# The last tile of an expert layer, worked in two halves of its columns

**Profile.** One profiled execution on the slowest core, in us unless ns is written; L12 is line 12 of the kernel. 1 busy time (PEld: TensorE's weight loads), 2 busy tenths in 40 slices (PEclk: granted clock), 3 DMA queues, 4 the chain that ended last, 5 costly groups with the idle time before them and its releaser, 6 DMA issues.

```text
span 314.4 us, 6679 instructions
## 1 busy us (share of the span) xinstructions
PE 306.6 (98%) x2344; PEld 268.8 (86%) x2344; DVE 239.5 (76%) x562; ACT 189.7 (60%) x493; POOL 106.8 (34%) x230
## 2 busy tenths in 40 slices
PE   8889999999999999999999999999999999999995
PEld 8668799989999998888787878887778789999994
DVE  3898787994487998898856886878785475978763
ACT  2579676523425355668874698687765562767641
POOL 1263211030010452696775668354556001000000
PEclk9969999999999999999999999999999999999999
DMA  7999794000000300317777573174536200000001
GB/s 185 241 325 294 254 323 137 0 4 0 2 0 2 83 2 1 137 78 204 200 195 211 140 229 102 57 211 146 187 115 188 69 0 1 19 18 19 17 33 35
DMA packets 26479, 35.06 MB, mean 112 GB/s; under 512 B 7116, under 2 KB 20877, under 8 KB 26318
## 3 DMA queue, kind: packets, MB, share of 16 engines
q1 hardware_dynamic: 26446, 34.63, 36.7%
HBM read 25.19 MB, written 9.44 MB: 110 GB/s over the span
## 4 chain that ended last, share of the span: by engine, by line
PE 88%; DVE 4%; DMA 3%; POOL 2%; SPq 1%; issue 1%; ACT 1%; DVEq 0%; POOLq 0%
PE bank L1519 33%; PE bank L1753 9%; PE bank L1673 9%; PE bank L1743 8%; PE bank L1710 8%; PE bank L1723 4%; PE bank L1806 4%; DMA stage<-in_wgu 3%; PE bank L1633 2%; PE bank L1543 2%; PE bank L1809 2%; POOL P L509 2%; PE bank L1793 2%; PE bank L1610 1%; PE bank L1596 1%
## 5 line engine op out<-in xcount | busy, mean ns | idle before, releaser
L509 POOL TENSOR_SCALAR P<-P,rowrcp 128x256 f32<-128x256 f32 x128 | 59.9, 487 | 43.9 <-DVE rowrcp L1172 43.0
L707 ACT ACTIVATE P<-bank,negmax 128x256 f32<-128x256 f32 x128 | 59.0, 478 | 21.1 <-DVE negmax L1176 10.5
L1176 DVE TENSOR_REDUCE negmax<-bank 128x4 f32<-128x1024 f32 x32 | 38.5, 1210 | 4.0 <-PE bank L1710 3.9
L1519 PE MATMUL bank<-XH,WH 128*128 128x256 f32 x128 | 38.2, 298 | 0.0
L1519 PE MATMUL bank<-XL,WH 128*128 128x256 f32 x128 | 36.1, 282 | 0.0
L1519 PE MATMUL bank<-XH,WL 128*128 128x256 f32 x128 | 36.1, 282 | 0.0
L1743 PE MATMUL bank<-PT,KVN 128*64 128x256 f32 x256 | 31.2, 385 | 0.0
L1753 PE MATMUL bank<-NN,ctx 128*128 128x256 f32 x128 | 29.3, 383 | 0.0
L1673 PE MATMUL bank<-wd,hb 128*128 128x256 f32 x128 | 28.8, 381 | 0.0
L1753 PEld LDWEIGHTS bank<-NN,ctx 128*128 128x128 f32 x128 | 23.8, 190 | 3.6
L1673 PEld LDWEIGHTS bank<-wd,hb 128*128 128x128 f32 x128 | 23.9, 190 | 3.5 <-issue 0.4
(11 more groups left out here) (149 smaller groups left out, 790.2 us busy)
## 6 DMA issues: line engine op xcount, KB each, us to landing
spill_area<-T SPq DMA_DIRECT2D x16, 512.0 KB, 2.8
PT<-spill_area SPq DMA_DIRECT2D x64, 128.0 KB, 3.0
stage<-in_wgu SPq DMA_DIRECT2D x4, 512.0 KB, 9.8
woT<-in_woT SPq DMA_DIRECT2D x4, 512.0 KB, 8.8
wq<-in_wq SPq DMA_DIRECT2D x4, 512.0 KB, 10.5
kcqT<-in_kcqT SPq DMA_DIRECT2D x4, 384.0 KB, 11.0
stageM<-in_gup SPq DMA_DIRECT2D x16, 96.0 KB, 2.7
X<-in_x SPq DMA_DIRECT2D x4, 256.0 KB, 4.2
```

What stands on the lines that cost most here:

```text
L509: last = pool.tensor_scalar(at, at, rowrcp[:, u % 4, h:h + 1], 1.0, ALU.mult, ALU.mult)
L707: last = act.activation(Pb[1][:, h, :] if u % 2 else Pb[0][:, :, :, h, :], at, ACT.Exp, bias=negmax[:, u % 4, h:h + 1], accum_out=rowsum[: ...
L1176: dve.tensor_reduce(negmax[:, u % 4, :], bank[:, 2 * (u % 2):2 * (u % 2) + 2, :].rearrange("p a (h s) -> p (a h) s", h=2), AX.X, ALU.max, ...
L1519: last = pe.matmul(dst, a, m, start=(n == 0), stop=(n == 3 * len(pairs) - 1))
```

**Old kernel.**

| what | before |
|---|---|
| median of three launches | 317.93 us (316.21, 317.93, 318.44) |
| the profiled launch, its own time | 316.16 us |
| its span in the trace | 314.4 us |
| TensorE busy (PE) | 306.6 us, 98% of the span |
| VectorE busy (DVE) | 239.5 us, 76% |
| ScalarE busy (ACT) | 189.7 us, 60% |
| GpSimd busy (POOL) | 106.8 us, 34% |
| share of TensorE in the chain that ended last | 88% |

**Computes.**

```python
gu = gate_up_proj[dominant_experts]          # 8 groups
dn = down_proj[dominant_experts]
h = jnp.einsum('th,goh->tgo', x, gu)
gate, up = jnp.split(h, 2, axis=-1)
act = jax.nn.silu(gate) * up                 # 8 x 96 = 768 columns
y = jnp.einsum('tgi,ghi->tgh', act, dn)
out = jnp.einsum('tg,tgh->th', w_tg, y)      # weighted by the router
x = x + out
```

**Patch.** For the last tile alone, each step is done in two halves of 384 columns, which are three chunks each. VectorE signals when the first four groups are weighted; TensorE transposes the first three chunks between the high and the low products of tile 6; eviction, rest and down products each wait for their half.

```diff
+LAST = 7
...
+        m_first = sem("m_first")
...
@@ at_high(t)
-                act.activation(actT[t % 2][:].rearrange("p (a c) s -> p a (c s)", a=2),
-                               bank[:, 2 * (t % 2):2 * (t % 2) + 2, 0:384], ACT.Copy).then_inc(at_out, 1)
+                if t < LAST:
+                    act.activation(actT[t % 2][:].rearrange("p (a c) s -> p a (c s)", a=2),
+                                   bank[:, 2 * (t % 2):2 * (t % 2) + 2, 0:384], ACT.Copy).then_inc(at_out, 1)
+                    return
+                for a in range(2):
+                    if a:
+                        act.wait_ge(at_ready, t + 2)
+                    act.activation(actT[t % 2][:, 3 * a:3 * a + 3, :].rearrange("p c s -> p (c s)"),
+                                   bank[:, 2 * (t % 2) + a, 0:384], ACT.Copy).then_inc(at_out, 1)
@@ at_low(t)
+                for a in range(2):
+                    if a:
+                        dve.wait_ge(at_out, t + 2)
+                    dve.tensor_tensor(aTL[t % 2][:, 3 * a:3 * a + 3, :].rearrange("p c s -> p (c s)"),
+                                      bank[:, 2 * (t % 2) + a, 0:384],
+                                      f32(actT[t % 2][:, 3 * a:3 * a + 3, :]).rearrange("p c s -> p (c s)"), ALU.subtract).then_inc(at_lo, 1)
@@ weighted(t)
+                    if t == LAST and g == NG // 2 - 1:
+                        last.then_inc(m_first, 1)
                 last.then_inc(m_act, 1)
@@ act_transpose(t)
-            def act_transpose(t):
-                pe.wait_ge(m_act, t + 1)
-                for c in range(6):
+            def transpose_chunks(t, chunks):
+                for c in chunks:
                     last = pe.transpose(bank[:, 2 * (t % 2) + c // 3, (c % 3) * P:(c % 3 + 1) * P],
                                         actb[t % 2][:, c * P:(c + 1) * P], ident[:, :])
                 last.then_inc(at_ready, 1)
+
+            def act_transpose(t):
+                pe.wait_ge(m_act, t + 1)
+                transpose_chunks(t, range(3 if t == LAST else 0, 6))
@@ moe_down(t)
                 for c in range(6):
+                    if t == LAST and c == 3:
+                        pe.wait_ge(at_out, t + 2)
                     for w in (dnH, dnL):
                         pe.matmul(bank[:, 6, 0:D], actT[t % 2][:, c, :], w[:, c, :], start=(c == 0 and w is dnH), stop=False)
+                if t == LAST - 1:
+                    pe.wait_ge(m_first, 1)
+                    transpose_chunks(LAST, range(3))
                 pe.wait_ge(at_lo, t + 1)
                 for c in range(6):
+                    if t == LAST and c == 3:
+                        pe.wait_ge(at_lo, t + 2)
                     last = pe.matmul(bank[:, 6, 0:D], aTL[t % 2][:, c, :], dnH[:, c, :], start=False, stop=(c == 5))
                 last.then_inc(dn_ready, 1)
```

**After the run.** Change in run time: -0.27%.

| what | before | after |
|---|---|---|
| median of 22 launches each | 317.37 us (316.21 to 318.59) | 316.35 us (315.74 to 318.55) |
| ratio of the times | 1 | 0.9973, 95% interval 0.9961 to 0.9985 |
| span of the profiled launch | 314.4 us | 314.0 us |
| TensorE busy | 306.6 us | 306.5 us |
| share of TensorE in the chain that ended last | 88% | 90% |

0.27% of 317.37 us is 0.86 us, with an interval of 0.48 to 1.24 us; the quotient of the two medians alone would be 0.9968. The page after, read beside the one before, shows no work saved: each engine is busy for the same time to within 0.6 us, and the halves are one instruction more each on VectorE and ScalarE.

The account below looks back on a forecast made before the run. TensorE was taken to set the end, idle 0.87 us behind one whole eviction; releasing the last down product at 308.63 in place of 309.38 gains 0.75 us of 318, giving 317.2 us, range 315.4 to 318.3.

Parts of the forecast that it names:

- half an eviction: Last tile, ScalarE: each half eviction takes half of 0.82 us; the first runs under tile 6's low products.
- the last wait: Last tile's down product: released by tile 6's add freeing the accumulator, at 308.63 in place of 309.38, gaining 0.75 us.
- The step from the add to TensorE: Handoff from tile 6's add on VectorE to the last tile's down product on TensorE: 0.04 us.
- Half a rest: Last tile, VectorE: two rests, half of 0.96 us each, follow the add and end near 309.6, before the low products.
- the second eviction: Last tile, ScalarE: half of 0.82 us, ending near 308.95 under the first six high products, so nothing waits.
- The way to the other side: Last tile: halves cost nearly as much as wholes, eating most of the gain; median among the higher launches, 318.4 us.

**Why the prediction was right, and where its terms were off.**

**Main cause.** The kernel became 0.27% faster (0.86 us, interval 0.48 to 1.24) because TensorE no longer stands still behind one eviction of all six chunks of the last tile. Before, six transposes (0.73 us) and the 0.82 us eviction on ScalarE lay one behind the other between the down products of tile 6 and of tile 7, the last, and TensorE was idle for 0.90 us. (A down product is twelve products with the rounded high part, then six with the rest; they are called high and low products here.) After the change it is idle for 0.28 us. The stage from the start of tile 6's down product to the start of the closing add shrank from 6.21 to 5.51 us, and nothing else in the kernel was changed.

**Which part pays.** In the prediction's working three of the last tile's transposes go ahead of tile 6's low products, so that the first half eviction runs under those products. The runs say that halving is what pays, and that the pull ahead is hardly needed. With the halved eviction, rest and down product alone, and no transposes pulled ahead, the stage lasted 5.56 us, a gain of 0.65 of the 0.70 us, because the down product starts after three transposes and half an eviction. With the three transposes pulled ahead alone, and a whole eviction, it lasted 6.16 us, a gain of 0.05 us. The prediction's own terms could have shown this: half of the six transposes (0.37 us) and half of the eviction (0.41) make an estimated 0.78 us without any pull, no less than the 0.75 forecast with it. Both shares rest on the trace of one launch each. The launches agree with no gain from the pull alone (ratio 0.9995, interval 0.9978 to 1.0012); for the halves alone they leave it open (0.9996, 0.9969 to 1.0024).

**What releases the down product.** The prediction said that the add of tile 6, which frees the shared accumulator, would be the last wait, since the pulled transposes delay that add by 0.37 us. It was: the add starts 2.51 us behind tile 6's down product in place of 2.18, a delay of 0.33 us, it stands in the chain after the change, and with a second accumulator for tile 7 the stage fell further, to 5.11 us. So the pull ahead is worth little as long as the accumulator is shared: it hides the first eviction but pushes back the add, and the down product starts 3.08 us behind tile 6's (308.98 - 305.90) with the pull and 3.11 us (309.79 - 306.68) without it. The second accumulator in turn should need the pull: without it the add had ended at 309.28, before the half eviction released the down product at 309.79. A second accumulator without the pull was not run.

**The sum.** 0.75 us were forecast for the stage and 0.70 measured. Three terms were off. The step from the add to TensorE was put at 0.04 us and took 0.14. Half an eviction was put at half of 0.82, 0.41 us, and took 0.49. Half a rest (VectorE's value minus the rounded high part) was put at 0.48 us and took 0.55; the two, which overlap a little, took 1.07. The eviction and the rests cost nothing, because both had slack: the second eviction ended at 309.23, inside the first six high products, and the rests at 309.82, before the low products at 310.49. The 0.10 us of the handoff lay on the path, and so did 0.02 us by which the add was longer in the chain. In return the low products ended and released the add 0.04 us sooner than forecast, and the twelve high products took 1.67 us in place of 1.70; what is left is the 0.05 us.

The Trainium skill, "ScalarE: Activation LUTs", section "What ACT_TABLE_LOAD costs", gives an activation with immediate scale and bias 186 ns + 0.833 ns per column, by which 384 columns come to an estimated 506 ns and 768 to 826. The trace agrees to within 0.02 us, with 0.49 and 0.81 us. An eviction of 384 columns took 0.49 us and one of 768 took 0.81; by estimate that leaves some 0.17 us fixed, by which an eviction cut in two is longer in sum, unless the two overlap: back to back, in the kernel without the pull, they took 0.87 us together.

**The predicted time.** 317.2 us was forecast and 316.35 measured, inside the range of 315.4 to 318.3. Most of the 0.85 us between them is the base: the forecast subtracted from a median of three launches, 317.93 us, and that of 22 is 317.37. The rest lies in the gain, 1.02 us between the two medians against 0.75; the stage in the trace shows 0.70, inside the interval of the ratio. That the time fell inside the range says little for the mechanism: no gain at all, 317.37 us, lies inside it too. What bears the mechanism out is the stage and the chain.

**The way to the other side.** Against its own forecast the prediction set half instructions that cost nearly as much as whole ones and so eat the gain. That did not come about: a half eviction took 0.49 of 0.81 us and its surplus was hidden. Nor would it have cost what the prediction said. With 0.81 us for each half the second eviction, which started at 308.74, would by estimate have ended at 309.55, still before the seventh high product, the first that needs it, at 309.77. The other part of that case, that the median lands among the higher launches, didn't happen over 22 launches; its 318.4 us lay above the prediction's own range.

**What to carry to other kernels.**

Where the last piece of work goes through a chain of engines with nothing left to fill the waits, cutting that piece in two pays by the part of each stage that the next one no longer waits for; here it was half the transposes and half the eviction, 0.65 of 0.70 us. Before moving a producer ahead of other work on the same engine, see who waits for that other work: here the pushed-back products fed an add that frees a shared accumulator, which turned the won time into a wait, and a second bank gave another 0.40 us in the trace. When a gain is smaller than the scatter of launches, read it in the trace from a mark just ahead of the change, and let the launches only confirm that it isn't contradicted.

**What the runs showed of the hardware.**

From ScalarE's eviction to TensorE's next product the chain shows 0.04 us (in the kernel before, with the halves alone and with the pull alone), and from VectorE's add 0.14 us in the kernel after. The releasing engine alone doesn't account for the 0.10 us more: in the same trace VectorE's weighting of an earlier tile released TensorE's transposes after 0.04 us (252.51 to 252.55). Nor do the transposes that TensorE ran just ahead of the wait, since they ran there in the three kernels with 0.04 us as well. The cause stays open.

Two rests of 384 columns back to back took 1.02 us in the kernel without the pull, where one of 768 took 0.96: the cut costs VectorE 0.06 us. In the kernel after they took 1.07 us, with the second starting right behind the second half eviction. Both costs were hidden here. Two evictions back to back took 0.87 us, 0.06 more than one whole; apart from each other they took 0.49 each.
